# Ten source tiles of each relational layer gathered row by row from SyncE, adjacency stores issued by ScalarE

**Trace summary.** The page is one execution under the profiler, slowest core; times in us unless marked ns, Lnnn a source line. Parts: engine busy times, 40 slices in busy tenths (PEclk is TensorE's granted clock), DMA queues, the critical chain, the costliest instruction groups (busy, mean ns, idle before and its releaser), DMA issues.

```text
span 1946.2 us, 32221 instructions
## 1 busy us (share of the span) xinstructions
PE 1657.4 (85%) x9643; PEld 1375.5 (71%) x9643; DVE 1181.4 (61%) x4040; ACT 476.8 (24%) x1016; POOL 1235.4 (63%) x1302
## 2 busy tenths in 40 slices
PE   5787787878777777788889889888989999999997
PEld 3676666667666666676777777777777887777776
DVE  7978766656655656566776767675454564422355
ACT  2002111111211111122322322232455122533332
POOL 6777777777777777777777777777777774000000
PEclk9889999899999999999999999999999999999999
DMA  8334444444444444344444444444555442210011
GB/s 260 106 110 119 114 116 116 119 115 114 118 116 116 117 116 115 112 128 124 136 125 124 134 129 124 126 136 136 164 158 158 125 129 73 79 48 1 9 41 47
DMA packets 144637, 221.63 MB, mean 114 GB/s; under 512 B 79518, under 2 KB 99886, under 8 KB 144462
## 3 DMA queue, kind: packets, MB, share of 16 engines
q0 software_dynamic: 62016, 169.04, 30.5%
q1 hardware_dynamic: 77454, 45.63, 8.3%
q10 hardware_dynamic: 4992, 4.88, 0.8%
HBM read 202.30 MB, written 17.13 MB: 113 GB/s over the span
## 4 chain that ended last, share of the span: by engine, by line
PE 52%; DMA 35%; POOL 5%; issue 4%; DVE 3%; ACT 1%; DVEq 0%; ACTq 0%
PE bank L981 21%; DMA RY<-in_x,si 21%; DMA RY<-H,di 14%; PE bank L1206 9%; PE bank L840 8%; POOL RY L330 5%; PE bank L890 2%; PE bank L1172 2%; PE bank L1216 2%; PE bank L823 1%; PE bank L1261 1%; PE bank L807 1%; PE bank L905 1%; PE bank L957 1%; PE bank L863 1%
## 5 line engine op out<-in xcount | busy, mean ns | idle before, releaser
L981 PE MATMUL bank<-RY 128*128 128x128 f32 x5160 | 779.0, 291 | 241.1 <-DMA RY<-in_x,si 155.2
L981 PEld LDWEIGHTS bank<-RY 128*128 128x128 f32 x5160 | 685.8, 198 | 350.4 <-DMA RY<-in_x,si 199.7
L330 POOL DMA_INDIRECT RY<-in_x,si x645 | 616.3, 956 | 200.9 <-issue 138.0
L330 POOL DMA_INDIRECT RY<-H,di x630 | 600.1, 953 | 191.9 <-issue 140.7
L600 DVE TENSOR_SCALAR RY<-iot,c,wgt 128x128 f32<-128x128 f32 x1290 | 456.1, 359 | 393.2 <-PE bank L981 391.9
L681 ACT CAST RY<-bank 128x320 uint8<-128x320 f32 x215 | 91.3, 424 | 724.1 <-PE bank L823 718.9
L478 DVE TENSOR_SCALAR RY<-iotN,bcol 128x320 bf16<-128x320 f16 x645 | 213.0, 330 | 0.0
L1206 PE MATMUL bank<-Ar,hs 125*128 125x500 f32 x800 | 204.2, 405 | 0.0
L592 DVE TENSOR_TENSOR RY<-RY,bank 128x256 f32 x430 | 178.7, 416 | 26.0 <-issue 15.2
L840 PE MATMUL bank<-RX,RY 128*128 128x256 f32 x704 | 187.6, 395 | 2.4 <-DVE RY L592 1.8
L840 PE MATMUL bank<-RY 128*128 128x256 f32 x704 | 182.7, 385 | 3.3 <-DVE RY L592 3.1
(11 more groups left out here) (141 smaller groups left out, 1228.0 us busy)
## 6 DMA issues: line engine op xcount, KB each, us to landing
RY<-in_x,si POOLq DMA_INDIRECT x645, 2.8
RY<-H,di POOLq DMA_INDIRECT x630, 2.8
Ad<-RY SPq DMA_DIRECT2D x215, 40.0 KB
A<-Ad SPq DMA_DIRECT2D x22, 312.5 KB, 3.3
D<-Ad SPq DMA_DIRECT2D x20, 305.2 KB
RX<-in_basis ACTq DMA_DIRECT2D x2, 2048.0 KB, 20.6
AhG<-Ad SPq DMA_DIRECT2D x6, 610.4 KB
H<-RY SPq DMA_DIRECT2D x22, 128.0 KB
```

The source lines that it names most:

```text
L330: e.indirect_dma_start(G[0:k, n % NG, :], None, table, bass.IndirectOffsetOnAxis(ap=index[0:k, t:t + 1], axis=0)).then_inc(s_land[n % NG], 16)
L981: mm = e.matmul(bank[2 + wg % 3][:, c * 128:(c + 1) * 128], G[0:k, n % NG, c * 128:(c + 1) * 128], S[0:k, n % NSS, :], start=(i == 0 and n ...
```

**Old kernel.**

| | before |
|---|---|
| median of 3 runs | 1948.28 us (1942.9 to 1950.41) |
| profiled execution, its time / span | 1948.2 us / 1946.2 us |
| PE busy | 1657.4 us (85%) |
| PE weight load busy | 1375.5 us (71%) |
| DVE busy | 1181.4 us (61%) |
| ACT busy | 476.8 us (24%) |
| POOL busy | 1235.4 us (63%) |
| last gather of layer 0 / of layer 1 begins | 816.5 us / 1629.1 us |

**Reference program.**

```python
for l in range(2):                                    # relational
    W = einsum('rb,bio->rio', coeff[l], basis[l])     # 8 relations
    all_h = einsum('ni,rio->rno', h, W)
    h = segment_sum(all_h[etype, src] * norm, dst, 2500) + bias[l]
    if l < 1: h = relu(h)
x = layernorm(x + h)
h = x @ W_in + b_in
for l in range(3):                                    # mean over neighbours
    agg = segment_sum(h[src], dst, 2500) / deg
    h = relu(agg @ W_agg[l] + h @ W_self[l] + b_hid[l])
out = layernorm(x + h @ W_out + b_out)
```

**Change tried.** Tiles 78, 137, ... 609 (ten, 59 apart) of each relational layer are no longer gathered by POOL. SyncE issues 128 DMAs of one row (1 KB) for each of them, spread over the 59 tiles of its instruction stream that end 12 tiles ahead of the tile's use, into two buffers of their own (in the tile `ei`, free by then). The row addresses come from an extra input with these tiles' source indices, which DVE multiplies by 1024 at tile 20 and SyncE reads into registers eight at a time. POOL's 16 buffers go round over the tiles that remain. ACT now issues the stores of the adjacency counts behind its own cast. The table H1 gets its row of zeros at the end instead of at the beginning, so that SyncE and POOL use the source indices unshifted in both layers; its last 128 rows and this row are zeroed at the start.

```diff
+ROW_TILES = [78 + 59 * j for j in range(10)]
+ROW_LEAD = 12
+ROW_PARTS = range((len(ROW_TILES) + 3) // 4)
...
+def row_plan():
+
+    plan = {}
+    for j, tile in enumerate(ROW_TILES):
+        lo, hi = (ROW_TILES[j - 1] - ROW_LEAD if j else 2), tile - ROW_LEAD
+        for r in range(128):
+            plan.setdefault(lo + r * (hi - lo) // 128, []).append((j, r))
+    return plan
...
+POOLED = [n for n in range(2 * T) if n % T not in ROW_TILES]
+PLACE = {n: p for p, n in enumerate(POOLED)}
...
-    H1z = dram("H1", (N + 1, D))
-    H1 = H1z[1:N + 1, :]
+    H1 = dram("H1", (N + 1, D))
...
+        GS = ei[:, 0:512].bitcast(F32).rearrange("p (s f) -> p s f", f=256)
+        GS8 = ei[:, 0:512].bitcast(U8).rearrange("p (s f) -> p s f", f=4 * D)
...
-            t = n % T
+            t, slot = n % T, PLACE[n] % NG
             k = edge_rows(t)
-            e.indirect_dma_start(G[0:k, n % NG, :], None, table, bass.IndirectOffsetOnAxis(ap=index[0:k, t:t + 1], axis=0)).then_inc(
-                s_land[n % NG], 16)
+            e.indirect_dma_start(G[0:k, slot, :], None, table, bass.IndirectOffsetOnAxis(ap=index[0:k, t:t + 1], axis=0)).then_inc(
+                s_land[slot], 16)
...
+            e.memset(h1w[:, 0, :], 0.0).then_inc(s_zero, 1)
...
-            for n in range(FIRST, 2 * T):
-                if n >= NG:
-                    e.wait_ge(s_sum, n - NG + 1)
+            for p in range(FIRST, len(POOLED)):
+                n = POOLED[p]
+                e.wait_ge(s_sum, POOLED[p - NG] + 1)
...
-                rows_of(e, n, x if n < T else H1z[0:LOW + 1, :] if n < T + FIX else H1z, si if n < T else siF if n < T + FIX else si1)
+                rows_of(e, n, x if n < T else H1, siF if T <= n < T + FIX else si)
...
-            e.tensor_scalar(si1, sf, 1.0, None, ALU.add).then_inc(s_fixi, 1)
             e.wait_ge(s_fixi, 1)
-            e.scalar_tensor_tensor(siF, sf[:, 0:FIX], 1.0, lowm, ALU.add, ALU.mult).then_inc(s_fixi, 1)
+            e.scalar_tensor_tensor(idxf, sf[:, 0:FIX], float(-N), lowm, ALU.add, ALU.mult).then_inc(s_fixi, 1)
+            e.wait_ge(s_fixi, 3)
+            e.tensor_scalar(siF, idxf, float(N), None, ALU.add).then_inc(s_fixi, 1)
...
+                if l == 0 and t == 20:
+                    e.wait_ge(s_ix, 16 * len(ROW_PARTS))
+                    at = di[0:32 * len(ROW_PARTS) - 31, 0:512]
+                    e.tensor_scalar(at, at, 4 * D, None, ALU.mult).then_inc(s_at, 1)
...
+            if w == 0:
+                e.wait_ge(s_prep, 40)
+            r = row_base(e, ba2i[0:1, w:w + 1], 8 * (N - 1))
             if w >= 4:
                 e.wait_ge(s_ad, 16 * (w - 3))
             e.wait_ge(s_cnt, a + 1)
             e.copy(Aw8[:, w % 4, :], bank[6 + w % 2][:, 0:NB]).then_inc(s_aw8, 1)
+            if w > 0:
+                e.wait_ge(s_ad, 16 * w)
+            e.wait_ge(s_aw8, w + 1)
+            e.dma_start(Adw[bass.ds(r, 128), :], Aw8[:, w % 4, :]).then_inc(s_ad, 16)
...
+                if g == 0:
+                    e.wait_ge(s_zrow, 32)
...
+        def row_number(l, t):
+
+            return l * len(ROW_TILES) + ROW_TILES.index(t)
...
-                    if c == 0:
-                        e.wait_ge(s_land[n % NG], 16 * (n // NG + 1))
-                    mm = e.matmul(bank[2 + wg % 3][:, c * 128:(c + 1) * 128], G[0:k, n % NG, c * 128:(c + 1) * 128],
+                    if n in PLACE:
+                        rows = G[0:k, PLACE[n] % NG, c * 128:(c + 1) * 128]
+                        if c == 0:
+                            e.wait_ge(s_land[PLACE[n] % NG], 16 * (PLACE[n] // NG + 1))
+                    else:
+                        q = row_number(l, n - l * T)
+                        rows = GS[:, q % 2, c * 128:(c + 1) * 128]
+                        if c == 0:
+                            e.wait_ge(s_row[q % 2], 16 * 128 * (q // 2 + 1))
+                    mm = e.matmul(bank[2 + wg % 3][:, c * 128:(c + 1) * 128], rows,
...
-        def sp_counts(e, a):
-            w, i = divmod(a, TA)
-            if i < TA - 1:
-                return
-            r = row_base(e, ba2i[0:1, w:w + 1], 8 * (N - 1))
-            if w > 0:
-                e.wait_ge(s_ad, 16 * w)
-            e.wait_ge(s_aw8, w + 1)
-            e.dma_start(Adw[bass.ds(r, 128), :], Aw8[:, w % 4, :]).then_inc(s_ad, 16)
...
-        def sp_zero_row(e):
-            e.wait_ge(s_zero, 1)
-            for k in range(2):
-                e.dma_start(H1z[0:1, 128 * k:128 * k + 128].rearrange("o p -> p o"), zero[:, 0:1]).then_inc(s_zrow, 16)
+        def sp_zero_rows(e):
+
+            e.wait_ge(s_zero, 2)
+            e.dma_start(H1[LOW:N, :], h1w[:, 0, :]).then_inc(s_zrow, 16)
+            e.dma_start(H1[N:N + 1, :], h1w[0:1, 0, :]).then_inc(s_zrow, 16)
+            e.wait_ge(s_zrow, 32)
+
+        def sp_indices(e):
+
+            for i in ROW_PARTS:
+                e.dma_start(di[32 * i:32 * i + 1, 0:512], src_rows[i:i + 1, :]).then_inc(s_ix, 16)
+
+        def bytes_of(table):
+            return table.bitcast(U8).rearrange("(o n) f -> o (n f)", o=1)
+
+        def sp_rows(e, l, t):
+
+            table = bytes_of(x if l == 0 else H1)
+            for j, r in ROWS.get(t, []):
+                q = l * len(ROW_TILES) + j
+                if l == 0 and j + r == 0:
+                    e.wait_ge(s_at, 1)
+                if l == 1 and j + r == 0:
+                    e.wait_ge(s_h1, 16 * NW)
+                if r == 0 and q > 1:
+                    e.wait_ge(s_sum, (q - 2) // len(ROW_TILES) * T + ROW_TILES[(q - 2) % len(ROW_TILES)] + 1)
+                if r % 8 == 0:
+                    half, at = divmod(j * 128 + r, 512)
+                    _, regs[:] = nc.values_load_multi_w_load_instructions(
+                        di[32 * half:32 * half + 1, at:at + 8], engines=[mybir.EngineType.SP], min_val=0, max_val=(N - 1) * 4 * D,
+                        skip_runtime_bounds_check_because="indices are numbers of rows of the table")
+                e.dma_start(GS8[r:r + 1, q % 2, :], table[0:1, bass.ds(regs[r % 8], 4 * D)]).then_inc(s_row[q % 2], 16)
...
-                sp_zero_row(e)
+                sp_zero_rows(e)
+                sp_indices(e)
             for t in range(T + (TAIL if l == 0 else 2)):
                 n = l * T + t
+                sp_rows(e, l, t)
...
+        "src_rows": np.ascontiguousarray(np.concatenate([np.asarray(src).reshape(-1)[128 * t:128 * (t + 1)] for t in
+                                                         ROW_TILES + [0] * (4 * len(ROW_PARTS) - len(ROW_TILES))]).reshape(-1, 512)),
```

More of the change, by code:

```diff
@@ L96 @@
 LASTG = len(GROUPS) - 1
+ROWS = row_plan()
+POOLED = [n for n in range(2 * T) if n % T not in ROW_TILES]
+PLACE = {n: p for p, n in enumerate(POOLED)}
 NU = 2 * NC * LASTG
@@ L147, in take, with program @@
     e.sem_clear(sem)
-def program(nc, x, ramp, ramp_col, srcT, dstT, etT, wT, large, small, basis, coeff, bias, W_in, b_in, W_agg, W_self,
+def program(nc, x, ramp, ramp_col, src_rows, srcT, dstT, etT, wT, large, small, basis, coeff, bias, W_in, b_in, W_agg, W_self,
             b_rows, W_out, b_out, out):
@@ L231, in program @@
         bas = [bas0, bas1]
-        P, Cs, lowm, srcB, siF = lay(RX, ((FIX, 128), F32), ((2, 128), F32), *[((FIX,), F32)] * 2, ((FIX,), I32))
-        si1 = di[:, :]
+        P, Cs, lowm, srcB, idxf, siF = lay(RX, ((FIX, 128), F32), ((2, 128), F32), *[((FIX,), F32)] * 3, ((FIX,), I32))
         (Mr, Nr, Aw8, Mp, G, S, W2, ZA, Ew, Pg, hw, h1w, xw, xT, hwn) = lay(
@@ L268, in program @@
         s_land = [sem(f"s_land{i}") for i in range(NG)]
+        s_ix, s_at, s_row = sem("s_ix"), sem("s_at"), [sem("s_row0"), sem("s_row1")]
         s_sel, s_sum = sem("s_sel"), sem("s_sum")
@@ L1057, in sp_load_x @@
             e.dma_start(xw[:, g % 2, :], x[bass.ds(r, 128), :]).then_inc(s_xw[g % 2], 16)
-        def sp_zero_row(e):
-            e.wait_ge(s_zero, 1)
-            for k in range(2):
-                e.dma_start(H1z[0:1, 128 * k:128 * k + 128].rearrange("o p -> p o"), zero[:, 0:1]).then_inc(s_zrow, 16)
+        def sp_zero_rows(e):
[24 more added lines that the diff above has]
+                e.dma_start(GS8[r:r + 1, q % 2, :], table[0:1, bass.ds(regs[r % 8], 4 * D)]).then_inc(s_row[q % 2], 16)
+        regs = []
         def sp_layer(e, l):
             if l == 0:
-                sp_zero_row(e)
+                sp_zero_rows(e)
+                sp_indices(e)
             for t in range(T + (TAIL if l == 0 else 2)):
                 n = l * T + t
+                sp_rows(e, l, t)
                 for g, k in STEPS[l].get(t, []):
@@ L1074, in sp_layer @@
                         sp_post(e, g)
-                if t < T:
-                    for a in COUNTS.get(n, []):
-                        sp_counts(e, a)
                 if l == 1:
@@ L1772, in _ @@
                 sp_layer(e, 0)
-                for a in COUNTS["between"]:
-                    sp_counts(e, a)
                 for g in range(2):
@@ L1821 @@
```

(2 more changed lines are left out.)

**After the run.** The edit saved 0.96% of the run time.

The changed kernel takes 1928.59 us (median of 8 runs, 1927.14 to 1932.68). The kernel before took 1947.70 us beside it (8 runs). The ratio is 0.9904, with a 95% interval of 0.9892 to 0.9916: 19.1 us less. The profiled execution took 1925.29 us, with a span of 1923.5 us. It is quicker than all eight, so its span lies 22.7 us under that of before where the medians lie 19.1 us apart.

The account below looks back on a forecast made before the run. POOL's gathers were taken to pace the kernel until about 1500 us, PE after that. Layer 0 gains 12.6 us and layer 1 10 us: 1948.3 - 22.6 = 1925.7 us, predicted as 1926, range 1918 to 1942 us.

Parts of the forecast that it names:

- layer 1's share: Layer 1: the first eight row tiles, ahead of 1500 us, give 10 us; the last two, where PE is full, about nothing.
- the forecast sum: Whole kernel: gains of 12.6 us in layer 0 and 10 us in layer 1, together 22.6 us off 1948.3 us.
- GpSimd's gathers set the pace: Until about 1500 us POOL gathers without really waiting for a buffer; one gather takes 1.26 us and PE can follow faster.
- The 200 and 92 us: PE's waits for gathered rows: about 200 us in layer 0, 92 us in layer 1, taken as room to follow.
- Layer 0 gives all ten: Layer 0: all ten gathers taken out count in full, 12.6 us.
- Step 4: SyncE, ACT and DMA engines: the added work stays off the path; a tile's rows take SyncE 46 to 51 us against 74.
- the 74 us that the plan leaves: SyncE's time to issue one tile's 128 rows: 59 gathers x 1.26 = 74 us.
- the estimated 0.36 to 0.40: SyncE's us per row, with one instruction loading eight registers; 46 to 51 us for a tile.
- The strongest way to the other side: SyncE: a row over 0.58 us; at 0.7 a tile takes 90 us, total about 2240. Chance of over 0.5% slower: 0.09.

**Why the prediction was right.**

It said 1926 us, 1918 to 1942, faster, and the time is 1928.59 us. The mechanism was right: GpSimd (POOL) does nothing but issue gathers, and with ten a layer fewer the kernel is 19.1 us faster. Two smaller parts were not right: layer 1's share was put too high, and what the single-row DMAs cost on SyncE's queue was put at nothing. That the forecast sum (22.6 us) and the difference between the two profiled spans (22.7 us) agree is luck, since some 3 us of that difference is where TensorE's clock dipped.

1. **The main cause: GpSimd's gathers set the pace, and ten a layer less is ten times 1.26 us less while TensorE can follow.** Right, and shown. In the traces the last gather of layer 0 begins at 804.6 instead of 816.5 us, and GpSimd's longest idle time before a gather (for issue or for TensorE) stays at 0.4 us (in a second profile of the changed kernel it was 1.7 us, behind 1500 us). The 200 and 92 us that the forecast took for TensorE's waits for rows are those of its weight loads; its matmuls waited 155.2 and 68.1 us, so the room to follow was there all the same. With all gathers put back on GpSimd, and everything else of the change kept, the kernel took 1950.73 us against 1949.81 before (ratio 1.0006, 0.9997 to 1.0015). So the whole gain hangs on the freed gathers, and moving the adjacency stores to ScalarE and the zero row to the table's end is together neutral within the noise. The Trainium skill, in "Trainium Kernel Development and Optimization", Key Constraints, says that issuing DMAs from several engines only saves the sequencer's issue time, since all run on the same 16 DMA engines. Here that issue time was the bound, so saving it was worth the 19.1 us.

2. **Layer 0 gives all ten, 12.6 us.** Nearly: 11.9 us by the first trace of the changed kernel, 9.3 us by the second (gathers of 802.1 us from first to last start, against 811.4 before). With row tiles in layer 0 alone the kernel was 9.6 us faster (6.6 to 12.1), so 12.6 was a little too high.

3. **Layer 1 gives eight of ten, 10 us, because TensorE is full behind 1500 us.** The reason holds. Over both layers the last gather came 24.2 us earlier, but TensorE's last gathered rows only 22.6 us, and that with a lucky clock: behind the degree sums TensorE's order of work was the same and dense, and 123.6 us against 126.7 us is the clock's 0.99 against 0.96. The last tiles' head start was lost there. The size was too high: up to the end of the degree sums (which TensorE works on from 1361 to 1510 us before the change) layer 1 had gained 19.5 - 11.9 = 7.6 us (last degree matmul at 1490.2 instead of 1509.7 us). Of this 7.0 us were there when the degree sums began; during them, where two row tiles should have given 2.5 us, 0.6 us came. Step 4 has the cause.

4. **What is added stays off the path.** This is the step that failed. It weighed the rows alone against the 74 us that the plan leaves for the 128 rows of a tile, and asked of the DMA engines only whether they slow the gathers. It did not ask what else stands in SyncE's queue behind a burst of rows. In layer 1, from tile 418 on, that is 20 loads of adjacency for the degree sums (degree loads, 305 KB each), one for every 6 tiles. ScalarE waited 51.4 us for them instead of 4.3, and TensorE for ScalarE. With the degree loads issued by ScalarE and all rows kept, the kernel took 1928.07 us, against 1933.79 us for the changed kernel on the same chip: 5.7 us, and the last degree sum came at 1492.6 instead of 1498.0 us. With the rows left out altogether it took 1927.66 us, so the degree loads are nearly all that the rows cost.

   Two things filled the queue. A row took 0.43 us (29 in 12.48 us, early in layer 0) and not the estimated 0.36 to 0.40, since the load that fills eight registers took 785 ns and not the 270 ns of a load of one. And the one row right behind each degree load held the queue for 1.1 to 1.3 us on average (20 rows, 22.4 and 25.5 us in the two profiles) where the median row took 0.23; this raised the average among the degree loads to 0.50 us (13 rows in 6.42 us), 6.5 us of the 7.5 us between two degree loads. From 1345 to 1480 us SyncE waited for other engines for 1.6 us in all. Which of the two weighs more, the place behind the rows or the held row, no run tells.

   Without this cost the gain on that chip is 1949.81 - 1928.07 = 21.7 us, and the forecast sum was 22.6. The 5.7 us are the cost on one occasion: by the ratios (0.9885 against the 0.9904 of the first measurement) it is 3.7 us, with intervals that overlap. The Trainium skill, in "Perfetto Trace Analysis", DMA Optimizations, says that balancing DMAs over the engines that can issue them may help where generating the descriptors is the bottleneck. The run with ScalarE issuing the degree loads agrees, with its 5.7 us.

5. **The strongest way to the other side: a row over 0.58 us, so that TensorE waits for the row tiles and the time is about 2240 us.** It did not come: TensorE has no wait for these rows in the profile. At 0.5 us on average in the tightest stretch it was nearer than the estimate made it.

What stays open: the changed kernel gained 19.1 us on one occasion (ratio 0.9904) and 16.0 us on another (0.9926). The last degree sum came 7.8 us later in the second profile (1498.0 against 1490.2 us). Of this 4.2 us were there when the degree sums began, with gathers of 949 ns in place of 946 from the start of the kernel on; 3.6 us came during the degree sums (151.2 against 147.6 us), where the rows right behind the degree loads took 25.5 us against 22.4, and where the degree loads and SyncE's rows made up 57% of the chain that ended last, against 19%. Why the same instructions took longer on the second occasion was not found.

**What to carry to other kernels.**

When an engine does nothing but issue, each item taken off it is worth its full cadence, as long as the consumer still waits for it at that place; count the items stretch by stretch. Before many small DMAs are put on a queue with room on average, look at what else stands in that queue and how often it falls due: here 13 rows took 6.5 of the 7.5 us between two loads with only two buffers, and that cost 5.7 of 21.7 us. Look too at the small DMA right behind a large one: here it held the queue for 1.1 us on average instead of 0.23. Compare medians rather than one pair of spans for differences of a few microseconds.

**What the runs showed of the hardware that had not been expected.**

- One load of eight registers from SBUF took 785 ns (527 to 1002), against 271 ns for one register: 0.1 us a value in place of 0.27, but not nearly free.
- A DMA of one 1 KB row occupied SyncE's queue for 228 ns, where the 128-row adjacency store before the change took 332 ns.
- A row DMA issued right behind a 305 KB degree load held SyncE's queue for 0.26 to 1.72 us, 1.12 us on average, against 228 ns for the median row. In the kernel before, the degree load that was issued 0.4 us behind another one took 1.58 us, against 0.29 for the median one. With the degree loads issued by ScalarE no row took over 0.49 us.
- POOL's gather instruction had a median of 946 ns in some executions and 949 ns in others: 949 in the changed kernel's second profile, in the one with the degree loads on ScalarE and in the one with rows in layer 0 only, in both layers. Over 1270 gathers that is some 4 us. The changed kernel's first profile has 946 with all its rows, so the rows alone do not bring it; but all three executions with 949 issue rows, and the three without rows have 946, so that the rows have no part in it is not shown.
- TensorE's clock dipped after the same 2.15 us of idle time in one execution (4.54 us for twelve matmuls) and not in the other (2.86 us). The same dense stretch behind the degree sums took 123.6, 125.1, 126.3, 126.7 and 126.7 us at granted clocks of 0.99, 0.99, 0.97, 0.97 and 0.96.
